# Expert results gathered back inside self attention, self attention's batches in one block, and shared experts among the routed tiles

## The chip, the cores and the metric

The kernel runs on one core of one Trainium2 chip. The metric is the device time of one execution in microseconds (us), here the median of three runs. The engines are TensorE (PE, its weight loads PEld), VectorE (DVE), ScalarE (ACT), GpSimd (POOL) and SyncE (SP, which only issues DMAs here).

## The reference, cut to what matters

A two-layer decoder on x of 4 batches x 512 tokens x 256 features. Six stages follow one another; every stage adds its result to x. The change touches the third and the fourth:

```python
x = x + _L0_attn_ref(_layernorm(x), ...)        # ssm
x = x + _L0_xattn_ref(_layernorm(x), ctx, ...)  # gather_attn
x = x + _L0_ffn_ref(_layernorm(x), ...)         # moe
x = x + _L1_attn_ref(_layernorm(x), ...)        # self_attn
x = x + _L1_xattn_ref(_layernorm(x), ctx, ...)  # cross_attn
x = x + _L1_ffn_ref(_layernorm(x), ...)         # peer

# moe: 64 experts, 8 per token, and shared experts that every token passes
h = silu(einsum('th,ehi->tei', x, Wg)) * einsum('th,ehi->tei', x, Wu) * coef[:, :, None]
moe_out = einsum('tei,eih->th', h, Wd)
shared = silu(x @ SWg) * (x @ SWu) @ SWd
return moe_out + shared

# self_attn: 16 heads of 16, causal, a learnt bias by distance
att = softmax(where(causal, -inf, q @ k.T / 4 + bias))
return (att @ v).reshape(B, T, C) @ proj_w.T + proj_b
```

## The kernel before

x lies in SBUF throughout (`x_res`, 16 tiles of 128 tokens, 4 tiles per batch). Each stage is a function; a stage loads its weights with `load_block`, ends in a barrier, and waits inside are semaphore waits written by hand, so every engine does its work in the order of the code.

**moe_stage.** After the routing, tokens are sorted by expert into 192 tiles of 128 slots. One block then runs the routed loop over 96 pairs of tiles. POOL gathers the tokens of a tile with an indirect DMA (`moe_xg`, L1904); SP loads the expert of a tile, 384 KB, into one of 8 slots (`moe_weights`, L2026; it waits until the slot's tile is done) and stores the results of a pair to HBM (`y_rows_scratch`, L2036). PE turns (L1929), multiplies by gate and up (L1945) and down (L1956). Only after the last pair come the shared experts: eight units of gate and up over 512 tokens (L1976) with ACT's silu (L2015) and DVE's product (L2078), then the down products (L1984) that DVE adds to x (L2083). Last comes the combine: for each of 16 x tiles and each of its 8 experts POOL gathers 128 result rows from `y_rows_scratch` (L1913, a ring `moe_back` of 8 buffers) and DVE adds them to x times the token's weight (L2091): 128 gathers and 128 additions, each addition waiting for the last.

**self_attn_stage.** `load_block` (11 DMAs), then a block that builds the bias slab: DVE sums the embedding and writes `sa_rows`, SP stores it and loads it back skewed (`sa_flipped`), PE flips 16 heads (L1039) and ACT copies them (`sa_slab`, L1046). Then a hardware loop over the 4 batches, each iteration a block with a barrier at its end. An iteration begins with its head: DVE's normalisation (L127 to L135, with a power on POOL, L152), PE's transposes (L162), ACT's copies (L173), projections q (L1069), k (L1074), v (L1080), and `sa_v` from DVE (L1213). Then come 16 units, u = 4q + g, for query tile q and head group g. Causality makes a unit of q work on q + 1 key tiles, so units 0 to 3 are small and 12 to 15 large. Per unit: four score products (L1093, PSUM banks 0 to 3, one set), DVE adds the bias and finds the row top (L1226, `sa_probs`), ACT's exponential (L1178), PE turns the four (L1106), ACT and DVE store two each (`sa_pT`, L1187 and L1236), PE multiplies by v two units later (L1119). Six, seven and eight units after a tile's first unit come its denominators (L1130), their inverse (L1248, L1250, L1138) and the output projection (L697), added to x by DVE (L706). The iteration ends with a tail in which only these last steps of tile 3 are left.

Of the kernel before, what the change touches and what calls it, by code (L numbers as in the profile page):

```python
# [14 lines left out]
P = 128  # L15
# [11 lines left out]
G = 4  # L27
# [932 lines left out]
def self_attn_stage(core, w, scratch):  # L960
    nc = core.nc
    ps, sem = core.ps, core.sem
    with ExitStack() as ctx:
# [22 lines left out]
        v = sb("v", [P, QT, H, STRIP])  # L986
# [7 lines left out]
        heads_T = sb("heads_T", [P, G, P])  # L994
        stats = sb("stats", [P, QT, 6])
# [16 lines left out]


        with nc.Block() as block:
            @block.vector
            def _(dve):
                dve.memset(v[:, :, :, DH:DH + 1], 1.0)
                dve.memset(v[:, :, :, DH + 1:STRIP], 0.0)
                dve.tensor_scalar(b_qn[:, :], b_q[:, :], -DH ** -0.5, None, ALU.mult)
                dve.tensor_reduce(tab[:, :, :], emb[:, :, :, :], AX.X, ALU.add).then_inc(sem("tab_ready"), 1)  # L1020
                dve.memset(rows[:, T:SLAB], -NEG)
                dve.wait_ge(sem("tab_turned"), 1)
                dve.tensor_scalar(rows[:, T - RELK:T], ps[0:H, 0, 0:RELK], -1.0, None, ALU.mult)
                dve.tensor_scalar(rows[:, 0:T - RELK],
                                  ps[0:H, 0, 0:1].broadcast_to([H, T - RELK]), -1.0, None, ALU.mult)\
                    .then_inc(sem("rows_ready"), 1)

            @block.tensor
            def _(pe):
                pe.wait_ge(sem("tab_ready"), 1)  # L1030
                for a in range(RELK // P):
                    last = pe.transpose(ps[0:H, 0, a * P:(a + 1) * P], tab[:, a, :], core.ident[:, :])
                last.then_inc(sem("tab_turned"), 1)

                pe.wait_ge(sem("slab_loaded"), 16)
                for h in range(H):
                    if h >= 6:
                        pe.wait_ge(sem("slab_ready"), h - 5)
                    pe.matmul(ps[:, 1 + h % 6, :], flip[:, :], flipped[:, h, :], start=True, stop=True)\  # L1039
                      .then_inc(sem("slab_flipped"), 1)  # L1040

            @block.scalar
            def _(act):
                for h in range(H):
# [3 lines left out]
            @block.sync  # L1048
            def _(sp):
                sp.wait_ge(sem("rows_ready"), 1)  # L1050
                sp.dma_start(scratch, rows[:, :]).then_inc(sem("rows_stored"), 16)
                sp.wait_ge(sem("rows_stored"), 16)

                sp.dma_start(flipped[:, :, :], bass.AP(scratch.tensor, scratch.offset,
                                                       [[1, P], [SLAB, H], [1, T]]))\
                  .then_inc(sem("slab_loaded"), 16)
                sp.wait_ge(sem("slab_loaded"), 16)
        core.fresh()

        NU = QT * G  # L1060
        with nc.Fori(0, B) as b:
            with nc.Block() as block:
                @block.tensor
                def _(pe):
                    norm_pe(core, pe, xn)
                    pe.wait_ge(sem("xT_ready"), KC)
                    for g in range(G):
                        for c in range(KC):
                            last = pe.matmul(ps[:, 4 + g, :], w_q[:, c, g * P:(g + 1) * P], xT[:, c, :],  # L1069
                                             start=(c == 0), stop=(c == KC - 1))  # L1070
                        last.then_inc(sem("q_ready"), 1)
                    for g in range(G):
                        for c in range(KC):
                            last = pe.matmul(ps[:, g, :], w_k[:, c, g * P:(g + 1) * P], xT[:, c, :],  # L1074
                                             start=(c == 0), stop=(c == KC - 1))
                        last.then_inc(sem("k_ready"), 1)
                    pe.wait_ge(sem("q_stored"), G)
                    for q in range(QT):
                        for c in range(KC):
                            last = pe.matmul(ps[:, 4 + q // 2, (q % 2) * D:(q % 2 + 1) * D],  # L1080
                                             xT[:, c, q * P:(q + 1) * P], w_v[:, c, :],
                                             start=(c == 0), stop=(c == KC - 1))
                    last.then_inc(sem("v_ready"), 1)
                    pe.wait_ge(sem("k_stored"), G)

                    def scores(u):

                        q, g = divmod(u, G)
                        if u:
                            pe.wait_ge(sem("scores_read"), G * u)  # L1090
                        for j in range(G):
                            s = slice(STRIP * j, STRIP * (j + 1))
                            last = pe.matmul(ps[:, j, 0:(q + 1) * P], qT[s, g, q * P:(q + 1) * P],  # L1093
                                             kT[s, g, 0:(q + 1) * P], start=True, stop=True)
                        last.then_inc(sem("scores_ready"), 1)

                    def turn(u, j):

                        i = G * u + j
                        pe.wait_ge(sem("probs_ready"), i + 1)  # L1100
                        if i == 0 or i == 1:
                            pe.wait_ge(sem("v_stored"), 1)
                        else:
                            pe.wait_ge(sem("pT_act") if j % 2 == 0 else sem("pT_dve"), i // 2)
                        for k in range(u // G + 1):
                            last = pe.transpose(ps[:, 4 + j % 2, k * P:(k + 1) * P],  # L1106
                                                probs[:, i % PR, k * P:(k + 1) * P], core.ident[:, :])
                        last.then_inc(sem("p_turned"), 1)

                    def sum_values(u):  # L1110

                        q, g = divmod(u, G)
                        pe.wait_ge(sem("pT_act"), 2 * u + 2)
                        pe.wait_ge(sem("pT_dve"), 2 * u + 2)
                        if g == 0 and q:
                            pe.wait_ge(sem("sums_copied"), q)
                        for k in range(q + 1):
                            for j in range(G):
                                last = pe.matmul(ps[STRIP * j:STRIP * (j + 1), 6, g * P:(g + 1) * P],  # L1119
                                                 v[:, k, G * g + j, :], pT[:, (G * u + j) % PR, k * P:(k + 1) * P],  # L1120
# [1520 lines left out]
```

## Time and profile before

| | us |
|---|---|
| median of three runs | 3344.43 (3343.83 to 3346.7) |
| the profiled execution, device time | 3356.41 |
| its span, first to last instruction | 3354.5 |
| routed loop, first gather to last y store landed | 1124.2 to 1541.4 |
| shared experts after it | 1537.6 to 1581.0 |
| the rest of the combine | 1581.0 to 1734.0 |
| self attention's loads and slab | 1735.4 to 1780.6 |
| its four batches | 1780.6 to 2190.8 |

The profile counts time from the span's start. A page of it gives busy time per engine, the span in 40 slices, DMA queues, the chain of work that ended last, and groups of instructions; the trace answers closer questions: busy time in stretches, waits by pair of engines, and instructions in order of time. "PEclk" is TensorE's granted clock as a share of full speed: 1.00 is 2.4 GHz and 0.50 is 1.2 GHz.

### The profile page before, as it was taken

What the parts mean: (1) busy time and instruction counts of PE and PEld (TensorE: products, weight loads), DVE (VectorE), ACT (ScalarE), POOL (GpSimd) and SP (SyncE); (2) the same over time, 40 slices, a digit from 0 to 9 for tenths busy, and PEclk for the clock granted to TensorE, in tenths of its full rate; (3) what the DMA queues carried; (4) which work ended last, traced back from release to release, by engine and by line L of the source; (5) the groups of instructions that cost most, each with busy time, mean ns of one, the idle gap of its engine ahead of it and who ended that gap; (6) DMA issues with size and microseconds to landing.
All of it is one profiled execution on the core that took longest, in us unless ns stands there. A gap on an engine that the chain in (4) does not pass through costs nothing. (4 is left out here: it accounts for less than half of the span.)

```text
span 3354.5 us, 55175 instructions
## 1 busy us (share of the span) xinstructions
PE 2512.6 (75%) x21854; PEld 1944.3 (58%) x21854; DVE 1789.3 (53%) x4137; ACT 944.2 (28%) x1784; POOL 1159.2 (35%) x827
## 2 busy tenths in 40 slices
PE   4889898768744788877008888929996597979797
PEld 2567676545544677765004555616664486868796
DVE  2677767633447544323323456502324797887964
ACT  2674655222320122211005445502221111112010
POOL 0779788800000355432740000000000344445463
PEclk9999999888967999989558888859997798989898
DMA  3010101010000599993340000050200000000000
GB/s 109 1 51 1 51 1 51 1 67 27 13 26 13 185 349 328 325 236 109 105 143 8 2 2 2 1 223 4 75 1 0 1 3 2 2 2 2 2 2 27
DMA packets 100590, 214.05 MB, mean 64 GB/s; under 512 B 14708, under 2 KB 55928, under 8 KB 97912
## 3 DMA queue, kind: packets, MB, share of 16 engines
q1 hardware_dynamic: 78776, 151.95, 13.0%
q0 software_dynamic: 16528, 53.17, 5.8%
q10 hardware_dynamic: 5040, 5.47, 0.5%
q8 instruction: 177, 2.90, 0.4%
q14 instruction: 69, 0.57, 0.1%
HBM read 181.01 MB, written 29.53 MB: 63 GB/s over the span
## 5 line engine op out<-in xcount | busy, mean ns | idle before, releaser
L2360 POOL TENSOR_TENSOR pr_hot_w<-pr_hot_tile,pr_w_parts 128x512 bf16<-128x512 bf16 x192 | 324.5, 1715 | 259.2 <-DVE pr_hot_tile L2443 259.2
L550 DVE TENSOR_TENSOR_SCAN ssm_h<-ssm_dA,ps 128x1024 f32<-128x1024 f32 x128 | 290.8, 2280 | 142.8 <-PE ps L256 120.3
L525 POOL TENSOR_TENSOR ssm_h<-ssm_h,ssm_c_all 128x1024 f32<-128x1024 f32 x128 | 309.7, 2419 | 156.2 <-DVE ssm_h L550 155.9
L1904 POOL DMA_INDIRECT moe_xg<-x_rows_scratch,moe_token_row x192 | 189.6, 987 | 303.9 <-PE ps L1929 167.6
L256 PEld LDWEIGHTS ps<-ssm_diag_b,ssm_uT 128*128 128x128 f32 x2048 | 253.8, 197 | 59.2 <-issue 43.5
L2231 PE MATMUL ps<-pr_xT_old,pr_down 128*128 128x128 f32 x2048 | 251.0, 284 | 26.5 <-issue 16.9
L256 PE MATMUL ps<-ssm_diag_b,ssm_uT 128*128 128x128 f32 x2048 | 257.1, 280 | 11.3 <-DVE ssm_h L550 11.3
L2231 PEld LDWEIGHTS ps<-pr_xT_old,pr_down 128*128 128x128 f32 x2048 | 244.1, 199 | 34.3 <-issue 33.3
L1945 PE MATMUL ps<-moe_xgT,moe_weights 128*128 128x128 f32 x1536 | 206.1, 291 | 72.8 <-DMA moe_weights<-L_ffn_experts_dram 68.6
L1945 PEld LDWEIGHTS ps<-moe_xgT,moe_weights 128*128 128x128 f32 x1536 | 191.6, 203 | 86.9 <-issue 51.6
L2258 PE MATMUL ps<-pr_up,pr_act_h 128*128 128x256 f32 x1024 | 233.1, 390 | 9.4 <-DVE pr_act_h L2458 9.4
L2258 PEld LDWEIGHTS ps<-pr_up,pr_act_h 128*128 128x128 f32 x1024 | 199.4, 196 | 37.9 <-DVE pr_act_h L2458 9.9
L392 ACT ACTIVATE ssm_dA<-ssm_dt,ssm_a_neg 128x511 f32<-128x511 f32 x256 | 169.4, 712 | 134.6 <-DVE ssm_h L550 134.6
L2458 DVE TENSOR_TENSOR pr_act_h<-pr_act_h,ps 128x512 f32<-128x512 f32 x128 | 149.0, 1208 | 109.0 <-PE ps L2246 108.8
L267 PE MATMUL ps<-ssm_h,ident 128*128 128x512 f32 x256 | 141.7, 637 | 64.9 <-POOL ssm_h L531 64.7
L2048 DVE TENSOR_TENSOR moe_hid<-moe_gate,ps 128x256 f32<-128x256 f32 x96 | 40.5, 422 | 270.4 <-ACT moe_gate L2003 270.0
L531 POOL TENSOR_TENSOR ssm_h<-ssm_h 128x512 f32<-128x512 f32 x128 | 172.6, 1349 | 0.0
L2313 ACT ACTIVATE pr_act_h<-ps 128x512 f32<-128x512 f32 x128 | 76.5, 597 | 331.3 <-PE ps L2231 331.3
L1913 POOL DMA_INDIRECT moe_back<-y_rows_scratch,moe_slot_row x128 | 121.3, 948 | 97.7 <-issue 37.2
L2446 DVE TENSOR_TENSOR pr_hot_part<-pr_iota,pr_turned_old 128x2048 bf16<-128x2048 f32 x64 | 146.9, 2295 | 0.0
L2246 PE MATMUL ps<-pr_hot_w,pr_hot_part 64*128 64x32 bf16 x6144 | 88.6, 175 | 60.1 <-issue 50.3
L1178 ACT ACTIVATE sa_probs<-sa_probs,sa_top 128x128 f32<-128x128 f32 (+3 forms) x256 | 128.0, 552 | 16.9 <-DVE sa_top L1226 16.9
(333 smaller groups left out, 4500.8 us busy)
## 6 DMA issues: line engine op xcount, KB each, us to landing
moe_weights<-L_ffn_experts_dram SPq DMA_DIRECT2D x192, 384.0 KB, 6.1
y_rows_scratch<-moe_y SPq DMA_DIRECT2D x96, 256.0 KB, 6.6
ssm_c_all<-xdbl_scratch SPq DMA_DIRECT2D x16, 1024.0 KB, 4.7
ga_cT<-ctx_T_dram SPq DMA_DIRECT2D x4, 1601.0 KB, 6.7
ca_cT<-ctx_T_dram SPq DMA_DIRECT2D x4, 1601.0 KB
ca_cN<-ctx_dram SPq DMA_DIRECT2D x4, 1536.0 KB
sa_flipped<-rel_rows_scratch SPq DMA_DIRECT2D x1, 4096.0 KB, 12.9
pr_down<-L_ffn_down_T_dram POOLq DMA_DIRECT2D x1, 4096.0 KB, 19.4
```

Source lines behind the costliest of these rows:

```text
L256: last = pe.matmul(ps[:, HS * (s % 2) + i, q * P:(q + 1) * P], uT[:, d, q, :], diag_b[:, HS * part + i, q, :], start=True, stop=True)
L392: last = act.activation(dA[:, s % RING, i, 1:T], dt[:, b % 2, d, 1:T], ACT.Exp, scale=a_neg[:, d, HS * part + i:HS * part + i + 1])
L525: pool.tensor_tensor(hs, hs, c_all[:, HS * part:HS * (part + 1), :], ALU.mult)\
L531: pool.tensor_tensor(h[:, s % RING, 0, :], h[:, s % RING, 0, :], h[:, s % RING, 1, :], ALU.add)\
L550: dve.tensor_tensor_scan(h[:, s % RING, :, :].rearrange("p s t -> p (s t)"), dA[:, s % RING, :, :].rearrange("p s t -> p (s t)"), ps[:, HS ...
L1904: pool.indirect_dma_start(xg[:, i % RX, :], None, x_rows[:, :], bass.IndirectOffsetOnAxis(ap=token_row[:, i:i + 1], axis=0))\
L1945: last = pe.matmul(ps[:, 2 + u % 2, n * P:(n + 1) * P], weights[:, (2 * u + a) % RW, (m * KC + c) * FF:(m * KC + c + 1) * FF], xgT[:, u % ...
L2231: last = pe.matmul(ps[:, 2 + n % 2, i * P:(i + 1) * P], down[:, c, ED * n + i, :], xT_old[:, c, q * P:(q + 1) * P], start=(c == 0), stop=( ...
L2258: last = pe.matmul(ps[:, 1, (q % 2) * D:(q % 2 + 1) * D], act_h[:, q % 2, i, :], up[:, i, :], start=(i == 0), stop=(i == ET - 1))
L2360: last = pool.tensor_tensor(hot_w[:, r % 2, part, :, :], hot_tile[:, r % 2, :, :], w_parts[:, part, q, c * CG:(c + 1) * CG].unsqueeze(2) . ...
L2446: dve.tensor_tensor(hot_part[:, r % 2, :, :], iota[:, :].unsqueeze(1).broadcast_to([P, CG, P]), turned_old[:, 0, q, cols].unsqueeze(2).bro ...
L2458: dve.tensor_tensor(hs, hs, ps[:, weight_bank(r, a), :].rearrange("p (t i) -> p t i", i=ET), ALU.mult).then_inc(sem("weighted"), 1)
```

## The change

1. `moe_stage` no longer combines. Its block ends when the last y store has landed. `slot_row` and `coef8` now live outside it.
2. The shared experts are issued inside the routed loop: one unit of gate and up in every seventh pair from pair 0 (eight units), one down product of two x tiles in every fourth pair from pair 59 (eight).
3. `self_attn_stage` gathers. POOL issues 32 gathers for batch 0, then its power, then 32 for batch 1, and so on. DVE adds the 32 of batch 0 behind the slab's set-up and before the first normalisation; those of batch b + 1 in units 0 to 10 of batch b, three a unit (two in unit 10). The normalisation of batch b + 1 stands in units 12 (variances) and 13.
4. The slab's block and the four iterations become one block, unrolled, with no barrier. A batch's head stands in its unit 0, between the last steps of the batch before; `sa_v` has two buffers.

```diff
 # moe, DVE
-                for n in range(NT * TOPE):
-                    t, k = divmod(n, TOPE)
-                    dve.wait_ge(sem(f"back_{n % RC}_loaded"), 16 * (n // RC + 1))
-                    if n:
-                        dve.wait_ge(sem("added"), n)
-                    dve.scalar_tensor_tensor(out=core.x[:, t, :], in0=back[:, n % RC, :], scalar=coef8[:, t, k:k + 1],
-                                             in1=core.x[:, t, :], op0=ALU.mult, op1=ALU.add)\
-                        .then_inc(sem("added"), 1)
 # moe, PE
+        SH_EVERY = 7
+        DOWN_FROM = SH_EVERY * NSH * B + 3
                 for n in range(NP + 2):
                     if n < NP:
                         turn(n)
                     if 0 <= n - 1 < NP:
                         gate_up(n - 1)
+                    if n % SH_EVERY == 0 and n // SH_EVERY < NSH * B:
+                        shared_unit(n // SH_EVERY)
                     if 0 <= n - 2 < NP:
                         down(n - 2)
+                    if n >= DOWN_FROM and (n - DOWN_FROM) % 4 == 0 and (n - DOWN_FROM) // 4 < NT // 2:
+                        shared_down((n - DOWN_FROM) // 4)
 # self_attn, POOL
+                for b in range(B):
+                    for n in range(PER_BATCH * b, PER_BATCH * (b + 1)):
+                        t, k = divmod(n, TOPE)
+                        if n >= RC:
+                            pool.wait_ge(sem("added"), n - RC + 1)
+                        pool.indirect_dma_start(back[:, n % RC, :], None, y_rows[:, :],
+                                                bass.IndirectOffsetOnAxis(ap=slot_row[:, t, k:k + 1], axis=0))\
+                            .then_inc(sem(f"back_{n % RC}_loaded"), 16)
+                    pool.wait_ge(sem("var_ready"), b + 1)
+                    pool.tensor_tensor(rstd[:, :], rstd[:, :], core.neg_half[:, 0:QT], ALU.pow)\
+                        .then_inc(sem("rstd_ready"), 1)
 # self_attn, DVE
+                for n in range(PER_BATCH):
+                    add_expert(n)
+                variances(0)
+                normalise(0)
+                dve.wait_ge(sem("slab_ready"), H)
+                for s in range(UNITS + 5):
+                    b, u = divmod(s, NU)
...
+                    if b + 1 < B:
+                        for m in range(3 * u, min(3 * u + 3, PER_BATCH)):
+                            add_expert(PER_BATCH * (b + 1) + m)
+                        if u == NORM_AT:
+                            variances(b + 1)
+                        if u == NORM_AT + 1:
+                            normalise(b + 1)
 # self_attn, PE
+                for s in range(UNITS + 5):
+                    b, u = divmod(s, NU)
+                    begins = u == 0 and b < B
+                    if begins:
+                        turn_x(b, 0)
+                        turn_x(b, 1)
+                    elif s < UNITS:
+                        scores(s)
...
-        with nc.Fori(0, B) as b:
-            with nc.Block() as block:
```

What moved on VectorE in the first units of a batch. `sa_probs,sa_top<-ps,sa_slab` is the bias and top of one head, `sa_pT` a stored transpose. Before, units 0 and 1 of an iteration:

```order
L1226 ISA sa_top 128x1
L1226 ISA sa_probs,sa_top<-ps,sa_slab 128x128
L1226 ISA sa_top 128x1
L1236 COPY sa_pT<-ps 128x128
L1226 ISA sa_probs,sa_top<-ps,sa_slab 128x128
```

The same place now, the end of unit 0 and the start of unit 1, and the end of unit 1:

```order
L1321 ISA sa_top 128x1
L1276 SCALAR_TENSOR_TENSOR x_res<-sa_back,coef,x_res 128x256 x3
L1321 ISA sa_probs,sa_top<-ps,sa_slab 128x128
L1321 ISA sa_top 128x1
L1321 ISA sa_probs,sa_top<-ps,sa_slab 128x128
L1321 ISA sa_top 128x1
L1331 COPY sa_pT<-ps 128x128
L1321 ISA sa_probs,sa_top<-ps,sa_slab 128x128
L1321 ISA sa_top 128x1
L1321 ISA sa_probs,sa_top<-ps,sa_slab 128x128
L1321 ISA sa_top 128x1
L1331 COPY sa_pT<-ps 128x128
```

Three additions of the next batch's expert rows stand between the last rows of one unit and the first of the next.

TensorE where one batch ends and the next begins; an f32 product of one row here is two instructions in the trace, a transpose one. Before, the end of the iteration and, after the branch, the head at the loop's start:

```order
L697 MATMUL ps<-sa_w_o,sa_heads_T 128x256 x4
L1119 MATMUL ps<-sa_pT,sa_v 32x128 x16
L1130 MATMUL ps<-sa_spread,sa_sums_T 128x4 x4
L1138 MATMUL ps<-ident,sa_inv_den 128x128 x4
L697 MATMUL ps<-sa_w_o,sa_heads_T 128x256 x4
L1062 UNCONDITIONAL_BRANCH
L1061 REGISTER_ALU
L1061 COMPARE_AND_BRANCH
```

Now, the end of batch 0 and the start of batch 1:

```order
L1123 MATMUL ps<-ident,sa_inv_den 128x128 x4
L1043 MATMUL ps<-ident,sa_xn 128x128 x8
L1090 MATMUL ps<-ident,sa_probs 128x128 x8
L1054 MATMUL ps<-sa_xT,sa_w_q 128x512 x6
L1104 MATMUL ps<-sa_pT,sa_v 32x128 x16
L1090 MATMUL ps<-ident,sa_probs 128x128 x8
L1054 MATMUL ps<-sa_xT,sa_w_q 128x512 x2
L1054 MATMUL ps<-sa_xT,sa_w_k 128x512 x8
L1064 MATMUL ps<-sa_w_v,sa_xT 128x256 x8
L1079 MATMUL ps<-sa_kT,sa_qT 128x128 x4
L1132 MATMUL ps<-sa_w_o,sa_heads_T 128x256 x4
```

The projections of the next batch stand between the transposes of the last unit, and the last tile's denominators follow in units 2 to 4 of the next batch.

TensorE in the routed loop. Before, its end and the shared experts:

```order
L1929 MATMUL ps<-ident,moe_xg 128x128 x4
L1945 MATMUL ps<-moe_xgT,moe_weights 128x128 x8
L1956 MATMUL ps<-moe_weights,moe_hid 128x256 x2
L1945 MATMUL ps<-moe_xgT,moe_weights 128x128 x8
L1956 MATMUL ps<-moe_weights,moe_hid 128x256 x4
L1976 MATMUL ps<-moe_xT_all,moe_shared 128x512 x32
L1984 MATMUL ps<-moe_shared,moe_s_hid 128x256 x32
```

Now, one of the eight pairs that carry a unit:

```order
L2057 MATMUL ps<-ident,moe_xg 128x128 x4
L2073 MATMUL ps<-moe_xgT,moe_weights 128x128 x8
L2095 MATMUL ps<-moe_xT_all,moe_shared 128x512 x4
L2084 MATMUL ps<-moe_weights,moe_hid 128x256 x2
L2057 MATMUL ps<-ident,moe_xg 128x128 x4
```

Four of the 32 gate and up products stand between a pair's gate and up and the down product of the pair before.

## Rows read from the trace of the kernel before

**Rows 1.** The page's 40 slices of the span: busy share in tenths.

```profile
PE   4889898768744788877008888929996597979797
POOL 0779788800000355432740000000000344445463
```

**Rows 2.** Stretches: length, busy us PE, PEld, DVE, ACT, POOL, PEclk, DMA share, GB/s.

```profile
1140.00:1320.00 180.00, 154.63 (x1134) 141.09 (x1134) 75.19 (x130) 46.06 (x94) 95.14 (x95) 0.99 0.97 335
1400.00:1537.60 137.60, 99.71 (x632) 89.83 (x631) 30.06 (x54) 25.27 (x52) 40.23 (x43) 0.89 0.93 240
```

**Rows 3.** TensorE's waits, 1140 to 1320: us in total, times, longest us.

```profile
PE ps L1945 <- DMA moe_weights<-L_ffn_experts_dram: 23.6, 18, 2.9
```

**Rows 4.** Instructions in time: start us, us, engine, line, what [idle before]; one routed pair.

```profile
1390.24 0.60 PE L1929 MATMUL ps<-ident,moe_xg 128*128 128x128 f32 x4
1393.40 0.60 PE L1929 MATMUL ps<-ident,moe_xg 128*128 128x128 f32 x4
```

**Rows 5.** In time: shared experts, the first and the last gathers and additions.

```profile
1537.63 27.63 PE L1976 MATMUL ps<-moe_xT_all,moe_shared 128*128 128x512 f32 x64
...
1541.40 0.95 POOL L1913 DMA_INDIRECT moe_back<-y_rows_scratch,moe_slot_row  x1 [28.68 <-DMA y_rows_scratch<-moe_y]
...
1542.65 0.95 POOL L1913 DMA_INDIRECT moe_back<-y_rows_scratch,moe_slot_row  x1 [0.30 <-issue]
...
1566.11 14.08 PE L1984 MATMUL ps<-moe_shared,moe_s_hid 128*128 128x256 f32 x64 [0.85 <-DVE moe_s_hid L2078]
...
1580.95 5.78 DVE L2091 SCALAR_TENSOR_TENSOR x_res<-moe_back,moe_coef,x_res 128x256 f32<-128x256 f32 x10
...
1730.73 0.95 POOL L1913 DMA_INDIRECT moe_back<-y_rows_scratch,moe_slot_row  x1 [0.30 <-issue]
...
1733.52 0.48 DVE L2091 SCALAR_TENSOR_TENSOR x_res<-moe_back,moe_coef,x_res 128x256 f32<-128x256 f32 x1 [0.86 <-DMA moe_back<-y_rows_scratch,moe_slot_row]
```

**Rows 6.** The stretch of the combine, columns as in rows 2.

```profile
1581.00:1734.00 153.00, 0.00 (x0) 0.00 (x0) 61.97 (x128) 0.00 (x0) 113.73 (x120) 0.50 0.36 103
```

**Rows 7.** In time: self attention's first work and its first two normalisations.

```profile
1745.70 0.11 DVE L1017 MEMSET sa_v<- 128x64 f32 x1 [11.69 <-PEq L75]
1780.64 1.41 DVE L127 BATCH_NORM_STATS2 sa_stats<-x_res 128x6 f32 x4 [31.81 <-PEq L75]
...
1884.65 1.38 DVE L135 TENSOR_SCALAR sa_xn<-x_res,sa_mv,sa_rstd 128x256 f32 x4 [1.13 <-POOL sa_rstd L152]
1886.07 1.23 DVE L653 TENSOR_TENSOR x_res<-x_res,sa_b_o 128x1024 f32 x1
```

**Rows 8.** In time, PE: denominators, inverse, last units, projection, v, first scores of batches.

```profile
1844.87 1.06 PE L1138 MATMUL ps<-ident,sa_inv_den 128*128 128x128 f32 x8
...
1859.60 0.95 PE L1130 MATMUL ps<-sa_spread,sa_sums_T 128*128 128x4 f32 x8
...
1865.41 1.04 PE L1106 MATMUL ps<-ident,sa_probs 128*128 128x128 f32 x8
...
1868.32 1.89 PE L697 MATMUL ps<-sa_w_o,sa_heads_T 128*128 128x256 f32 x8
1870.14 1.08 PE L1119 MATMUL ps<-sa_pT,sa_v 128*32 128x128 f32 x32
...
1907.33 3.62 PE L1080 MATMUL ps<-sa_w_v,sa_xT 128*128 128x256 f32 x16
1910.88 0.50 PE L1093 MATMUL ps<-sa_kT,sa_qT 32*128 32x128 f32 x8
...
2118.84 0.50 PE L1093 MATMUL ps<-sa_kT,sa_qT 32*128 32x128 f32 x8
```

**Rows 9.** Stretches of batch 0, units 0-3, 4-7, 8-10; columns as in rows 2.

```profile
1806.34:1814.96 8.62, 6.53 (x61) 3.42 (x61) 6.13 (x38) 5.56 (x20) 0.00 (x0) 0.77 0.00 0
1814.96:1829.55 14.59, 14.59 (x126) 9.10 (x125) 9.65 (x43) 10.24 (x28) 0.00 (x0) 0.67 0.01 2
1829.55:1841.70 12.15, 11.75 (x130) 7.98 (x129) 9.64 (x32) 8.71 (x20) 0.00 (x0) 1.00 0.01 1
```

More of the change, by code:

```diff
@@ L994, in self_attn_stage @@
         heads_T = sb("heads_T", [P, G, P])
+        back = sb("back", [P, RC, D])
         stats = sb("stats", [P, QT, 6])
@@ L1011, in self_attn_stage @@
         ])
-        with nc.Block() as block:
[L1015 to L1026, printed above, removed]
+        NU = QT * G
@@ new lines, in project_qk @@
+                def project_qk(b, e):
+                    if e == 0:
+                        pe.wait_ge(sem("xT_ready"), KC * (b + 1))
+                    if e >= 4:
+                        pe.wait_ge(sem("qk_stored"), QK * b + e - 3)
+                    wt, g = (w_q, e) if e < G else (w_k, e - G)
+                    for c in range(KC):
+                        last = pe.matmul(ps[:, (2 + e) % 4, :], wt[:, c, g * P:(g + 1) * P], xT[:, c, :],
+                                         start=(c == 0), stop=(c == KC - 1))
+                    last.then_inc(sem("qk_ready"), 1)
@@ L1030, in _, with project_out @@
+                def project_out(t):
+                    pe.wait_ge(sem("heads_T_ready"), t + 1)
+                    for g in range(G):
+                        last = pe.matmul(ps[:, 7, 0:D], heads_T[:, g, :], w_o[:, g, :], start=(g == 0), stop=(g == G - 1))
+                    last.then_inc(sem("projected"), 1)
                 pe.wait_ge(sem("tab_ready"), 1)
@@ new lines, in _ @@
+                act.wait_ge(sem("bias_scaled"), 1)
+                for s in range(UNITS + 2):
+                    b, u = divmod(s, NU)
+                    begins = u == 0 and b < B
+                    if begins:
+                        copy_xT(b, 0)
+                        copy_xT(b, 1)
+                        if s:
+                            store_turned(s - 1, 0)
+                        for e in range(3):
+                            store_qk(b, e)
+                        if s:
+                            store_turned(s - 1, 2)
+                        for e in range(3, QK):
+                            store_qk(b, e)
+                        for j in range(G):
+                            weights(s, j)
+                    else:
+                        for half in range(2):
+                            if s - 1 < UNITS:
+                                store_turned(s - 1, 2 * half)
+                            if s < UNITS:
+                                weights(s, 2 * half)
+                                weights(s, 2 * half + 1)
+                    if s >= 5 and (s - 5) % G == 0:
+                        copy_sums((s - 5) // G)
```

552 lines of the change are left out of this document (303 added, 249 removed).

## The prediction

> **What bounds the kernel now.** I read the page's slices first, then busy time by stretches, then instructions in order of time around the two stages. The slices show one hole in TensorE's row in the middle of the run, two slices of 84 us with 0, and GpSimd at work in part of it [rows 1]. The stretch of it says what it is: in 153 us TensorE does nothing, GpSimd is busy 114 us and VectorE 62 [rows 6]. This is the combine. A gather keeps GpSimd 0.95 us and the next starts 0.30 us later [rows 5], so 128 gathers at 1.25 us set its length and the additions only follow. Before it TensorE works alone for 43 us on the shared experts [rows 5]. In the routed loop the 16 DMA engines are the bound: their share is 0.97 over 180 us, and TensorE waits 23.6 us for weights [rows 2, 3]. In self attention's units no single engine is: TensorE is busy 6.5 of 8.6, 14.6 of 14.6 and 11.8 of 12.2 us in three stretches of a batch [rows 9], and between two batches it works off a tail and a head.
>
> The sum is made against the profiled execution, 3356.4 us (span 3354.5). It is 12 us above the median of 3344.4; I take the difference that comes out of it off the median.
>
> **Shared experts in the routed loop.** The 64 and 64 instructions of the shared experts took 27.6 and 14.1 us [rows 5], 41.7 together. A unit of gate and up is an eighth of the first, 3.45 us, one in seven pairs. 1134 instructions in 180 us at 24 a pair are 47 pairs, 3.81 us each [rows 2]; TensorE alone can do a pair in 3.16 us [rows 4]. So seven pairs leave it 7 x 0.65 = 4.6 us, and 3.45 fit. The eight down products cost 1.76 us each in a later part of the loop, where TensorE is busy only 100 of 138 us [rows 2]. What covers the work is the DMA bound; loads of up to four pairs are outstanding, so a pause of 3.5 us should not empty the queues. At the loop's start, where the first unit precedes the first expert product and the clock is still low, I allow 3 us, and 1 us for queues that run short. Taken: +4, between 0 and 15; all of 41.7 is a rival.
>
> **The combine leaves the path.** The stage now ends when the last y store has landed, which is what the first gather waited for, at 1541.4 us; it ended with the last addition at 1734.0 [rows 5]. With the 4 us: 1541.4 + 4 - 1734.0 = **-188.6 us**.
>
> **Batch 0's additions come back.** Self attention's first normalisation began 34.9 us after the first work of its set-up [rows 7]. Now 32 gathers come first: 31 x 1.25 + 0.95 = 39.7 us, and the last addition ended 2.3 us after the last gather's 0.95 us [rows 5]: 42.0. The slab, the loads and the additions (0.58 us each, ten in 5.78) hide behind it. **+7.1 us.** For the first head I add 2 us: TensorE has stood idle for longer before it and may be at 1.2 GHz for more of it, and the first scores now wait for `sa_v`.
>
> **No barrier between batches.** From first scores to first scores three batches took 2118.84 - 1806.34 = 312.5, 104.2 us each; the last unit's own place in batch 0 ends at 1865.41, 59.1 us after its start [rows 8, 9]. What TensorE must still do before the next first scores: the last transposes and two sums of values, 1865.41 to 1868.32 and 1.08, 4.0; tile 3's denominators, inverse and projection, 0.95 + 1.0 + 1.85 = 3.8; eight transposes at about 0.22, 1.8; 32 instructions of q and k at 0.43 (27.63/64), 13.8; v 3.6 [rows 5, 8]; and 0.9 for copies of k and v that the scores wait for. Together 27.9, a period of 87.0. Three times 17.2 less: **-51.5 us**. This drops the normalisation, the load of ScalarE's table and the low clock at the head, since TensorE no longer stops there.
>
> **The additions in the units.** 32 additions of 0.58 us are 18.5 us on VectorE per batch, 12 in units 0 to 3, 12 in 4 to 7, 8 in 8 to 10: 6.9, 6.9 and 4.6 us. VectorE's idle time there is 8.62 - 6.13 = 2.5, 14.59 - 9.65 = 4.9 and 12.15 - 9.64 = 2.5 us [rows 9]. If all of it can be filled, the units grow by 4.4 + 2.0 + 2.1 = 8.5; if none, by 18.5. The additions stand where VectorE had ended a unit and waited for the next scores, so what is behind them in its queue is the next four bias rows, and behind those the next scores (one set of banks) and ScalarE. Most of the idle time lies just there, so I take 11.2, a quarter of the way. Three batches carry them: **+33.6 us** (25 to 56). GpSimd keeps up: 32 gathers are 40 us, eight are ready when a batch begins, and units 0 to 10 last 35.4 + 11.2 = 46.6 us.
>
> **The normalisations in units 12 and 13.** 2.0 us and 1.38 + 1.23 = 2.6 us on VectorE [rows 7]; units of four key tiles leave it under 1 us idle each. Taken +2.8 per batch, **+8.4 us** (0 to 14). The power on GpSimd stands behind that batch's gathers and is hidden by unit 12.
>
> **Sum:** -188.6 + 7.1 + 2 - 51.5 + 33.6 + 8.4 = -189.0 us, 3344.4 - 189.0 = **3155 us**.
>
> **A rule that speaks against it.** Gathers that ran beside busy DMAs and few VectorE instructions now run beside units in which VectorE is busy 72% [rows 9]. The Trainium skill, SBUF — State Buffer, section Who interferes with whom, says that VectorE in a mode with two ports shuts GpSimd out while GpSimd writes descriptors; its example is a transfer of 620 ns that takes 3100. A fivefold 0.95 us would be a gather every 5.0 us and, by the sum under rival 4, some 3495 us. Against it stands that the combine's gathers kept their 1.25 us beside the same additions from first to last [rows 5, 6]; the units read their sources from PSUM mostly, and only the normalisation and one small copy go from SBUF to SBUF.
>
> **Rivals.**
> 1. *The units become VectorE's.* The additions find none of the idle time, and TensorE, paused in every small unit, stays at the lower clock for longer than the stretch where it now shows 0.67 [rows 9]. 3 x (18.5 - 11.2) = 22, and 5 for norms and clock: 3182 us. For it: VectorE, TensorE and ScalarE hand each unit on in a chain. Against: VectorE's idle time is where the additions stand.
> 2. *They fill it.* 3 x (8.5 - 11.2) = -8 and the norms hidden, -8: 3139 us.
> 3. *The shared experts are not hidden.* TensorE's 86% in the routed loop is its bound after all, and a late TensorE frees weight slots late: +41.7 in place of +4: 3193 us. Against: its waits for weights.
> 4. *Slower than before: gathers can't be issued beside VectorE.* If the gather's pitch is p, batch 0 waits 32p - 40 more and each later batch 24p - 46.6 (eight are made ahead), in sum 104p - 180. It takes back 189 us at p = 3.55, slower from there. If a gather's 0.95 us advanced only while VectorE stands (28% of the units), p would be 0.95/0.28 + 0.3 = 3.7 and the time 3155 + 205 = 3360 us. Nothing in the rows shows such a pitch.
>
> **Chances.** The forecast (3143 to 3168) 0.50, rival 1 0.17, rival 2 0.13, rival 3 0.10, rival 4 0.03, and 0.07 for more than one of the small terms at the same end. The likeliest is 3155. The range reaches from every term at its low end, 3344 - 188.6 - 4 + 7 - 51.5 + 25 = 3132, less 10 for stretches at low clock that may vanish (units 4 to 7 of batch 3 and the tails), to rival 3 and a little over: 3122 to 3196. About 0.2% is what a measurement of this kernel can tell from no change. Only rival 4 is not faster: faster 0.96, within 0.2% 0.01, slower 0.03.
>
> **What would show it.** Routed loop: the span from first gather to last y store stays within 5 us of 417, with TensorE's waits for weights near zero in its first half. Set-up: first normalisation 42 us after VectorE's first work. Batches: first scores to first scores of 87 + 11 + 3 = 101 us where additions are carried (104.2 before), and about 76 us from the last batch's first scores to the end of it. Gathers: pitch 1.25 us where the ring is free, VectorE hardly ever waiting for `sa_back`. Wrong would be the sum if batch periods exceeded 108 us, or the loop grew by over 15.

## The result and the profile after

| | before | after |
|---|---|---|
| median, us | 3345.56 (3343.83 to 3362.45, 4 runs) | 3168.05 (3159.22 to 3173.77, 4 runs) |
| ratio | | 0.9456 [0.9415, 0.9497] |
| profiled execution, us | 3356.41 | 3162.55 |
| its span, us | 3354.5 | 3160.8 |

By the medians the change gives 177.5 us, by the profiled executions 193.9. The prediction was 3155, from 3122 to 3196. All medians here and below are of executions in the chip's faster state; of the changed kernels' executions one, of m2b_after_down, fell into a slower one (3345 us, mean granted clock 0.785) and is left out.

The page's slices of the changed kernel, to be held against rows 1:

```profile
PE   4889898858873588887478889289983978969797
POOL 0678788930000044443252330000000553544453
```

The two empty slices of TensorE's row are gone. A dip is left where batch 0's gathers stand, and GpSimd is busy in each slice of self attention that carries gathers.

**The routed loop.** Stretches, columns as in rows 2, and below them the waits of PE and SP from 1140 to 1320:

```profile
1140.00:1320.00 180.00, 160.84 (x1080) 137.14 (x1078) 73.57 (x127) 46.30 (x93) 86.01 (x87) 0.99 0.92 310
1320.00:1400.00 80.00, 71.22 (x496) 64.01 (x497) 31.35 (x55) 19.24 (x40) 37.99 (x40) 0.98 0.94 324
```
```profile
PE ps L2073 <- DMA moe_weights<-L_ffn_experts_dram: 15.8, 17, 2.5
PE ps L2073 <- ACT moe_xgT L2131: 2.7, 4, 0.8
```
```profile
SPq L2163 <- PE ps L2084: 49.8, 35, 5.4
```

Of the 1080 instructions a pair has 24 and every seventh pair 8 more of the shared experts: 42.9 pairs, 4.19 us each, where rows 2 had 3.81. TensorE is busy 0.89 of the time and still waits for weights, while the transfers' share has fallen from 0.97 to 0.92, so neither looks to be at its limit; r1_slots12 below tests it. SP waits for a tile's buffer to come free. From the first gather (1121.3) to self attention's first load (1554.3) the loop takes 433.0 us. Before, first gather to last y store took 417.2, and 1.4 more passed from the last addition to the first load: 418.6, so +14.4. The 417.2 is one profile; u1_unroll below runs the same expert stage and took 408.5.

**Set-up.** Instructions in order of time: start, us, engine, line, what, and the idle time before.

```profile
1564.32 0.69 DVE L1355 TENSOR_REDUCE sa_tab<-sa_emb 128x32 f32<-128x512 f32 x1 [13.30 <-PEq L75]
1564.92 0.95 POOL L1259 DMA_INDIRECT sa_back<-y_rows_scratch,slot_row  x1 [38.39 <-POOLq L75]
...
1566.17 0.94 POOL L1259 DMA_INDIRECT sa_back<-y_rows_scratch,slot_row  x1 [0.30 <-issue]
...
1606.45 0.48 DVE L1276 SCALAR_TENSOR_TENSOR x_res<-sa_back,coef,x_res 128x256 f32<-128x256 f32 x1 [0.73 <-DMA sa_back<-y_rows_scratch,slot_row]
1606.97 1.40 DVE L1283 BATCH_NORM_STATS2 sa_stats<-x_res 128x6 f32<-128x256 f32 x4
```

The pitch of the gathers is 1.25 us as in rows 5, and the normalisation follows VectorE's first work by 42.65 us. Rows 7 had 34.9.

**A boundary.** TensorE from the last unit of batch 0 to the first scores of batch 1, to be held against rows 8:

```profile
1706.72 5.42 PE L1054 MATMUL ps<-sa_xT,sa_w_q 128*128 128x512 f32 x12
1712.07 1.08 PE L1104 MATMUL ps<-sa_pT,sa_v 128*32 128x128 f32 x32
1713.08 1.09 PE L1090 MATMUL ps<-ident,sa_probs 128*128 128x128 f32 x8
1714.01 1.88 PE L1054 MATMUL ps<-sa_xT,sa_w_q 128*128 128x512 f32 x4
1715.73 7.03 PE L1054 MATMUL ps<-sa_xT,sa_w_k 128*128 128x512 f32 x16
1722.60 3.62 PE L1064 MATMUL ps<-sa_w_v,sa_xT 128*128 128x256 f32 x16
1727.09 0.50 PE L1079 MATMUL ps<-sa_kT,sa_qT 32*128 32x128 f32 x8 [0.88 <-DVE sa_v L1308]
```

TensorE stands still for 0.88 us in all of it. First scores come at 1634.08, 1727.09, 1826.06 and 1924.82: periods of 93.0, 99.0 and 98.8 us, where before had 104.5, 103.7 and 104.3.

**The units.** Stretches of units 0 to 3, 4 to 7 and 8 to 10 of batch 0 (rows 9), and unit 0 and 1 in time:

```profile
1634.08:1644.53 10.45, 7.65 (x61) 3.89 (x61) 8.72 (x46) 5.89 (x21) 6.46 (x7) 0.67 0.24 67
1644.53:1661.19 16.66, 15.04 (x125) 9.15 (x124) 14.47 (x55) 10.35 (x27) 12.70 (x14) 0.69 0.36 104
1661.19:1676.39 15.20, 12.07 (x129) 7.97 (x128) 13.43 (x41) 9.09 (x19) 4.16 (x5) 1.00 0.17 50
```
```profile
1635.49 1.66 DVE L1276 SCALAR_TENSOR_TENSOR x_res<-sa_back,coef,x_res 128x256 f32<-128x256 f32 x3
1635.63 0.50 PE L1079 MATMUL ps<-sa_kT,sa_qT 32*128 32x128 f32 x8 [1.05 <-DVE sa_top L1321]
...
1637.07 0.28 DVE L1321 CUSTOM_DVE_ANT_0 sa_probs<-ps,sa_slab 128x128 f32<-128x128 f32 x1
```

The scores of unit 1 are begun at 1635.63, and VectorE, which needs them 0.7 us later, gets to them at 1637.07, behind the third addition. Against rows 9 the three stretches grew by 1.83, 2.07 and 3.05 us, 7.0 in sum.

Between the two profiles the time divides so:

| part | predicted | after |
|---|---|---|
| routed loop to self attention's first load | +4 | +14.4 |
| combine off the path (after a loop of equal length) | -192.6 | -192.6 |
| load to first normalisation (batch 0's gathers) | +7.1 | +7.5 |
| first head | +2 | +1.4 |
| three periods: boundaries, additions, norms | -9.5 | -21.8 |
| last batch, to the next stage's first load | 0 | +2.2 |
| all stages ahead of the loop, all behind self attention | 0 | -4.8 |
| sum | -189.0 | -193.7 |

### The profile page after: what moved, and what is told of

It is laid out like the page before. It is cut to its first block and busy times, and to the rows that moved or that the text cites. A ratio compares the mean times of both kernels' runs of the same rounds, so it can differ in the third digit from the quotient of the medians.

```text
span 3160.8 us, 55073 instructions
## 1 busy us (share of the span) xinstructions
PE 2485.8 (79%) x21854; PEld 1931.3 (61%) x21854; DVE 1777.3 (56%) x4141; ACT 942.3 (30%) x1781; POOL 1163.8 (37%) x827
## 5 line engine op out<-in xcount | busy, mean ns | idle before, releaser
L2073 PE MATMUL ps<-moe_xgT,moe_weights 128*128 128x128 f32 x1536 | 199.5, 285 | 59.6 <-DMA moe_weights<-L_ffn_experts_dram 53.0
L1259 POOL DMA_INDIRECT sa_back<-y_rows_scratch,slot_row x128 | 127.4, 995 | 157.5 <-DVE x_res L1276 89.9
L1090 PE MATMUL ps<-ident,sa_probs 128*128 128x128 f32 x640 | 113.2, 299 | 33.4 <-DVE sa_pT L1331 20.0
```

The source lines that it names most:

```text
L2073: last = pe.matmul(ps[:, 2 + u % 2, n * P:(n + 1) * P], weights[:, (2 * u + a) % RW, (m * KC + c) * FF:(m * KC + c + 1) * FF], xgT[:, u % ...
```

## The experiments

Each of the prediction's terms is a theory of its own, and the runs take single terms out. The kernels of a group ran on one chip with the kernel before (3349.56 us median in the first group, 3350.28 in the second, 3350.49 in the third). "Loop" is from first gather to self attention's first load, in one profile.

### The changed kernel again, and two kernels that leave a part out

a0_after is the changed kernel as it is.

> The changed kernel itself, beside the others of this call. Theory and rivals alike: 3160 to 3174 us, routed loop (first gather to last y store landed) 432 us, periods from first scores to first scores 93, 99, 99 us, last batch 75 us.

3165.89 us, ratio 0.9446 [0.9403, 0.9489]; loop 429.5; periods 91.4, 98.6, 98.6.

s1_no_adds leaves out the gathers and additions of batches 1 to 3:

```diff
-                        for m in range(3 * u, min(3 * u + 3, PER_BATCH)):
-                            add_expert(PER_BATCH * (b + 1) + m)
```

> The gathers and additions of batches 1 to 3 are left out (batch 0 keeps its own), everything else is the changed kernel. It measures what the 96 additions cost in the units. Theory (their VectorE time beyond its idle time is on the path, about 9 us a batch, and the normalisation about 3): periods fall from 93, 99, 99 to about 85, 90, 90 and the kernel by 25 us. Rival (they fit the idle time): by under 8 us. Rival (all 18.5 us a batch count): by over 50 us.

3133.97 us, ratio 0.9358 [0.9326, 0.9390]. Periods 83.6, 85.7 and 85.6: against a0_after the additions cost 7.8, 12.9 and 13.0 us, 33.7 together (33.6 were predicted), and the kernel without them is 32 us faster. What they do is seen in batch 1's units 0 to 3 and 4 to 7, here:

```profile
1715.79:1726.05 10.26, 9.57 (x117) 7.00 (x117) 6.21 (x41) 6.77 (x23) 0.00 (x0) 1.00 0.00 1
1726.05:1739.14 13.09, 12.66 (x133) 8.55 (x132) 10.10 (x44) 9.25 (x25) 0.00 (x0) 1.00 0.01 3
```

and in the changed kernel:

```profile
1727.09:1741.63 14.54, 11.70 (x117) 8.16 (x117) 10.12 (x50) 6.79 (x23) 8.55 (x9) 0.83 0.23 66
1741.63:1760.16 18.53, 13.77 (x133) 8.81 (x132) 15.16 (x56) 9.69 (x25) 12.37 (x13) 0.95 0.31 88
```

The two stretches are 9.7 us longer with additions. TensorE is busy 3.2 us more for the same instructions, at a granted clock of 0.83 and 0.95 in place of 1.00, and idle 6.5 us more. So most of the price is idle time and about a third is clock. Batch 0 of s1_no_adds, and units 0 to 3 of its batch 2:

```profile
1632.20:1639.92 7.72, 6.30 (x60) 3.42 (x60) 5.00 (x37) 5.56 (x20) 0.00 (x0) 0.78 0.00 0
1639.92:1653.51 13.59, 13.41 (x125) 8.40 (x125) 9.55 (x43) 10.12 (x28) 0.00 (x0) 0.75 0.01 1
1801.46:1812.72 11.26, 10.53 (x117) 7.84 (x117) 6.26 (x41) 6.78 (x23) 0.00 (x0) 0.91 0.01 2
```

In batch 0 the additions make TensorE busy 3.0 us more and idle only 2.8 us more. Batches 1 and 2 pay more because of idle time, then, and not because of the clock. A likely reason is that in batch 0 TensorE runs at 0.67 to 0.78 with additions or without, and more of VectorE's work passes beside it; no run tests that. The third row shows that 1.00 is not what a kernel without additions always gets in these units: batches 2 and 3 of this run had 0.91 and 0.90.

m1_no_shared leaves out the shared experts (units, down products and their additions):

```diff
-                    if n % SH_EVERY == 0 and n // SH_EVERY < NSH * B:
-                        shared_unit(n // SH_EVERY)
...
-                        shared_down((n - DOWN_FROM) // 4)
```

> The shared experts are left out altogether; everything else is the changed kernel. It measures what they cost inside the routed loop. Theory (they pause TensorE, TensorE frees weight slots late, the DMA queues run short): the loop falls from 432 to about 417 us and the kernel by about 15 us. Rival (the loop of the changed kernel is longer for another reason, from run to run or by the position of the stage): the loop stays at 428 us or more. Rival of full cost: the loop falls by 40 us.

3143.61 us, ratio 0.9379 [0.9344, 0.9414]; loop 412.8, 17 to 20 us under the two profiles of the changed kernel. The medians are 22 us apart. So the shared experts cost some 20 of their 41.7 us: neither hidden (+4) nor laid bare (+41.7).

### Where the shared experts stand in the loop

m2_after_down issues a unit behind the down product of the pair, so that the buffer of a tile is freed ahead of it:

```diff
-                    if n % SH_EVERY == 0 and n // SH_EVERY < NSH * B:
-                        shared_unit(n // SH_EVERY)
                     if 0 <= n - 2 < NP:
                         down(n - 2)
+                    if n % SH_EVERY == 0 and n // SH_EVERY < NSH * B:
+                        shared_unit(n // SH_EVERY)
```

> Same work, only TensorE's order in the routed loop changes: a shared unit comes after the down product of the pair before, not ahead of it, so that product is no longer 3.6 us late and its two weight slots are freed on time. Theory (late slots): the loop falls from 432 to 420 to 426 us. Rival (it is TensorE's time that counts, wherever it stands): the loop stays at 432.

3160.77 us, ratio 0.9436 [0.9404, 0.9469]; loop 416.7. The median could not tell it from a0_after, the profile seemed to. It was run again, the same kernel:

> A second look at the changed kernel with the unit of the shared experts behind the down projection of the pair, not ahead of it, since its loop was 416.7 us in one profile (changed kernel 433.0, 429.5; 426.4 to 434.3 in the four others with the unit ahead) and its median only 5 us lower, with the intervals overlapping. Theory of late buffers: the loop is again 415 to 420, and the median 10 us or more under 3166. Rival, that the one profile was chance: the loop is within 426 to 434 and the median within 5 us of 3166.

3162.82 us, ratio 0.9436 [0.9410, 0.9462]; loop 429.0, and 432.3 in c1_head_down below, which has the same order. The 416.7 did not come again in either, and the expectation of the first run, 420 to 426, missed. With it falls the idea that one late release of a buffer is what matters. It is also a warning on loops of single profiles: with eight buffers nine profiles of kernels that have the shared experts in the loop gave 416.7 to 434.3, eight of them 426.4 or more.

m3_late moves the units to pairs 52, 55, ... 73 and the down products to pairs 81, 83, ... 95:

```diff
-        SH_EVERY = 7
-        DOWN_FROM = SH_EVERY * NSH * B + 3
+        SH_FROM = 52
+        SH_EVERY = 3
+        DOWN_FROM = 81
```

> Same work; the eight shared units stand in every third pair from pair 52, the downs in every second from pair 81, where many tiles are empty and TensorE has more idle time. Theory (late weight slots hurt only while the queues deliver at 350 GB/s): the loop falls from 430 to 415 to 420 us. Rival (it is the pauses, wherever they stand): the loop stays near 430.

3161.79 us, ratio 0.9429 [0.9395, 0.9463]; loop 426.4: nearer the rival. Late in the loop they are no cheaper than spread over it; other places were not tried.

### The gathers, and the unrolling alone

g1_upfront gathers and adds all 128 ahead of the first normalisation:

```diff
-                for n in range(PER_BATCH):
+                for n in range(PER_BATCH * B):
                     add_expert(n)
```

> All 128 gathers and additions stand ahead of the first normalisation; one block, unrolled, no additions in the units. It undoes the part 'a batch ahead'. Theory: 96 gathers at 1.25 us more in the set-up, +120, and periods as without additions, -34: +86 us, about 3252 us. Rival (gathers in the units are what is slow): under +60 us.

3254.02 us, ratio 0.9701 [0.9664, 0.9738]. The gathers of this kernel and those of the changed kernel (ns least, median, most; first and last start), in this order:

```profile
L1259 POOL DMA_INDIRECT sa_back<-y_rows_scratch,slot_row x128: 942/946/1200, 1566.8 to 1726.3; - x128
```
```profile
L1259 POOL DMA_INDIRECT sa_back<-y_rows_scratch,slot_row x128: 942/952/1912, 1564.9 to 1863.1; - x128
...
  DVE x_res L1276: 90.3, 31
  POOLq L75: 38.4, 1
  issue: 29.2, 97
  DMA sa_back<-y_rows_scratch,slot_row: 22.2, 26
```

159.5 us for 127 steps is 1.256 us. The 96 gathers of later batches put 120 us on the path (173.6 us from load to normalisation against 53.4) and free the units of 32.7; the kernel is 88 us slower than a0_after. Beside the units the median gather was hardly longer (952 ns), though three took 1879 to 1912. The rows below it are what VectorE and GpSimd waited for at this tile: GpSimd stood mostly because all eight buffers were full. VectorE's 22.2 us of waiting for rows all lie ahead of the first normalisation; in the units it never waited for one.

u1_unroll is the kernel before with only self attention unrolled; shared experts and combine are where they were:

```diff
-        with nc.Fori(0, B) as b:
-            with nc.Block() as block:
...
+                for s in range(UNITS + 5):
+                    b, u = divmod(s, NU)
```

> The kernel before (combine and shared experts in the expert stage as they were) with only self attention in one block, unrolled, without barriers, the next normalisation in units 12 and 13. Theory: periods from 104 to about 84 to 86 us, last batch +3, kernel 3350 - 55 = 3293 us. Rival (my working ahead of the run: a period of 87 + 3): -40, 3310 us.

3287.04 us, ratio 0.9802 [0.9771, 0.9833]: -63 us. Its first scores:

```profile
1793.24 0.50 PE L1078 MATMUL ps<-sa_kT,sa_qT 32*128 32x128 f32 x8 [0.88 <-DVE sa_v L1290]
...
1875.15 0.50 PE L1078 MATMUL ps<-sa_kT,sa_qT 32*128 32x128 f32 x8 [0.88 <-DVE sa_v L1290]
...
1960.70 0.50 PE L1078 MATMUL ps<-sa_kT,sa_qT 32*128 32x128 f32 x8 [0.88 <-DVE sa_v L1290]
...
2046.23 0.50 PE L1078 MATMUL ps<-sa_kT,sa_qT 32*128 32x128 f32 x8 [0.88 <-DVE sa_v L1290]
```

Periods 81.9, 85.6 and 85.5, 59.5 us less than the three of before, and 6.0 less from load to first scores. Its expert stage is that of the kernel before, line for line, and yet first gather to last y store took 408.5 us, 8.7 less than in the profile of before.

### Two edits for a faster kernel, and what they show

s2_head moves sixteen of a batch's additions beside the transposes and projections that TensorE works through from unit 15 to the next first scores, where VectorE has little to do; the others go two a unit into units 4 to 11:

```diff
+                        if b + 1 < B:
+                            for m in range(8):
+                                add_expert(PER_BATCH * (b + 1) + m)
...
+                            for m in range(8, 16):
+                                add_expert(PER_BATCH * (b + 1) + m)
...
-                        for m in range(3 * u, min(3 * u + 3, PER_BATCH)):
+                        for m in range(16 + 2 * (u - 4), 16 + 2 * (u - 3)) if 4 <= u < 12 else ():
```

> Same work; of a batch's 32 additions 16 stand in the head of the batch before (8 ahead of the last stored transpose, 8 ahead of sa_v), where VectorE waits for the projections, and 16 in units 4 to 11, two each. Theory (an addition costs where it stands between two units, and nothing where VectorE waits for the projections): periods fall from 91, 99, 99 to about 88, 92, 92 and the kernel by 15 to 20 us. Rival (TensorE's lower clock after the head costs the time, not VectorE's): periods fall by under 2 us each.

3141.43 us, ratio 0.9377 [0.9344, 0.9410], 24 us under a0_after, more than the 15 to 20 expected. Periods 86.2, 89.8, 88.2: the additions cost 9.3 us in place of 33.7 (11.4 and 11.9 in the two later kernels that place them so). Batch 1's units 0 to 3:

```profile
1720.36:1730.62 10.26, 9.57 (x117) 6.98 (x117) 6.22 (x41) 6.78 (x23) 1.19 (x2) 1.00 0.12 34
```

That is s1_no_adds's 10.26 us, at the full clock. Where the changed kernel's batch 1 pays 4.3 us for twelve additions in units 0 to 3, 5.4 for twelve in 4 to 7 and 3.0 for eight in 8 to 10, this one pays 0, then 1.8 for eight and 1.3 for six. So sixteen are nearly free beside the head, and two a unit cost less each than three. The run changes the place and the number at once and does not separate them.

r1_slots12 is the changed kernel with twelve weight buffers:

```diff
-RW = 8
+RW = 12
```

> The changed kernel with twelve buffers for the routed experts' weights in place of eight (48 KB more of a partition's memory at most; nothing else). Theory: shared experts lengthen the routed loop because the buffer of a tile comes free late when a shared unit stands ahead of the down projection, so that the weights' queues run short; with four more buffers a late release starves nothing: transfers in the stretch 1140 to 1320 back to a share of 0.97 (0.90 to 0.92 in the changed kernel, 0.97 before), the loop from first gather to the load of self attention 414 to 419 us (433.0 and 429.5 in two profiles of the changed kernel, 412.8 without the shared experts), the kernel's median about 12 us under the changed kernel's. Rival, TensorE's own time: the shared experts' 41.7 us of TensorE come in where TensorE is 0.89 busy, and no buffer helps: the loop stays at 426 to 434. Rival, the gathers of rows take their share of the transfers' time: also 426 to 434, with a transfer share of 0.97.

3124.36 us, ratio 0.9319 [0.9296, 0.9342], 42 us under a0_after; loop 386.8. The expectation, 12 us and a loop of 414 to 419, missed by a factor of three: its theory gave back only what the shared experts had added. Its stretches, and then SP's and TensorE's waits over the whole loop of the changed kernel and over its own:

```profile
1140.00:1320.00 180.00, 180.00 (x1274) 159.09 (x1273) 81.94 (x142) 53.84 (x108) 100.98 (x103) 1.00 1.01 366
1320.00:1400.00 80.00, 80.00 (x601) 75.52 (x600) 36.68 (x64) 23.55 (x48) 45.59 (x48) 1.00 1.03 369
```
```profile
SPq L2163 <- PE ps L2084: 128.0, 75, 9.8
...
PE ps L2073 <- DMA moe_weights<-L_ffn_experts_dram: 53.0, 39, 4.3
```
```profile
SPq L2163 <- PE ps L2084: 45.1, 41, 4.9
...
PE ps L2073 <- DMA moe_weights<-L_ffn_experts_dram: 23.2, 10, 5.8
```

TensorE does not stop once in these 260 us (its 23.2 us of waits come later); a pair takes 180 / (1274 / 25.14) = 3.55 us, shared experts included, less than the 3.81 us that a pair took before without them. The loop is 32 us shorter than that of the kernel before, which has no shared experts in it. So the transfers were not at their limit at 335 GB/s and a share of 0.97: they moved 366. What limited the loop was how much was on order. SP may ask for a tile only when a buffer is free, and with eight it waited 128 us for that. From 1140 to 1320 the loads of weights in the kernel before, the changed kernel and this one were (count, size, median us from issue to landing):

```profile
moe_weights<-L_ffn_experts_dram SPq DMA_DIRECT2D x94, 384.0 KB, 5.9
moe_weights<-L_ffn_experts_dram SPq DMA_DIRECT2D x86, 384.0 KB, 5.8
moe_weights<-L_ffn_experts_dram SPq DMA_DIRECT2D x99, 384.0 KB, 7.5
```

Count times median over 180 us estimates how many tiles were on order at a time: 3.1, 2.8 and 4.1. And since TensorE never stops here, it is now the bound of this stretch.

c1_head_down joins s2_head and m2_after_down; c2_head_down_slots is c1_head_down with twelve buffers.

> Two edits together: sixteen of a batch's additions beside the normalisation and the projections of the batch ahead (two per unit in units 4 to 11 for the rest), and the shared unit behind the down projection. The two lie in different stages, so the gains should add: 24 us from the first (3141.4 against 3165.9) and 5 to 15 from the second: 3127 to 3137. Rival, that the second is worth nothing: 3141.

> The two edits of the kernel before this one in the list and twelve buffers for the routed experts' weights. Theory of late buffers: the unit behind the down projection and more buffers mend the same thing, so little is left for the third edit: loop 412 to 417, kernel 0 to 5 us under the one with two edits. Rival, that TensorE's own time sets the loop: no difference at all.

c1_head_down: 3142.26 us, ratio 0.9373 [0.9352, 0.9394]; loop 432.3. The rival held: the order of unit and down product is worth nothing, as m2b_after_down said. c2_head_down_slots: **3097.61 us**, ratio 0.9247 [0.9225, 0.9269]; loop 384.6, periods 85.6, 91.3, 89.8. The expectation for it missed: the two edits don't mend the same thing, since the first of them mends nothing. The gains of s2_head and r1_slots12 add, 24 and 42 against 68 measured; within this group of runs the four buffers alone gave 44.7. The kernel beats the changed one by some 70 us.

## Why the prediction was right or wrong, point by point

The time was inside the range and 13 us above the forecast by the medians. By the terms two of six were off, by some 10 and 14 us in opposite directions, and that made the sum look better than its parts: so near a total was partly luck. Of the signs it named, the set-up's 42 us (42.65), the last batch's 76 (76.0 to the next stage's first load) and a VectorE that never waits for rows in the units held. A loop within 5 us of 417 and a TensorE that hardly waits for weights did not, and the periods, 93.0, 99.0 and 98.8, came in under the 101 named.

- **What bounds the loop: wrong.** "In the routed loop the 16 DMA engines are the bound" read a share of 0.97 as a limit. r1_slots12 moved 9% more per second on the same engines. The right reading was there to be had: TensorE waits for weights while SP waits for a free buffer, in the loop of the kernel before 103.5 us:

```profile
SPq L2025 <- PE ps L1956: 103.5, 74, 9.2
```

- **Shared experts in the loop, +4 (0 to 15): under-sized, and "loads of up to four pairs are outstanding, so a pause of 3.5 us should not empty the queues" is the step that failed.** A buffer is taken until its tile's down product, so four of the eight hold the pair in gate and up and the pair before it, and by the estimate above about three tiles were on order, not four pairs. The changed kernel's two profiles give +14.4 and +10.9 against the loop before, 9 more against u1_unroll's, m1_no_shared 17 to 20 for the shared experts themselves, and the transfers' share fell with TensorE's pauses. Rival 3 had slots freed late, at double the size, and put it down to TensorE as the bound. That it is the number of buffers and not the one product ahead of a down product, r1_slots12 and m2b_after_down show together.
- **The combine off the path: right**, the -192.6 us as worked out.
- **Batch 0's gathers, +7.1, and the head, +2: right**, +7.5 and +1.4; 42.65 us for a predicted 42.
- **Boundaries, -51.5: under-sized.** s1_no_adds's periods are 57.6 us under those of before with the normalisations of units 12 and 13 in them. In the trace these lengthen the two units by 1.2 and 1.5 us (8.4 predicted for three batches, 8.1 measured), so the boundaries gave 65.7. Two things were left out. Tile 3's last steps, 3.8 us a batch, were counted in full. They stand in units 1 to 4 of the next batch, and units 0 to 7 of batches 0 to 2 took 69.6 us in sum in s1_no_adds and 69.4 before: 11.4 us that were not paid. And from the last unit's first scores to the next batch's took 28.1 us in the mean (50.1 before), 29.0 by the prediction's parts without those steps: 2.7 more over three batches. Why the steps cost nothing is in part the clock: behind a barrier, in the kernel before, batch 1's units 0 to 3 were granted 0.63 and units 4 to 7 0.75; in s1_no_adds units 0 to 3 had 0.90 to 1.00 behind its three heads without one, and did 117 instructions in place of 61. The kernel before:

```profile
1910.88:1920.29 9.41, 7.44 (x61) 3.87 (x60) 6.30 (x38) 5.66 (x20) 0.00 (x0) 0.63 0.00 0
1920.29:1933.88 13.59, 13.38 (x125) 8.40 (x124) 9.56 (x43) 10.13 (x28) 0.00 (x0) 0.75 0.01 1
```

- **Additions, +33.6 (25 to 56): right in size**, 33.7 and, against the changed kernel's own profile, 35.9, but in part by luck. The prediction took 11.2 from batch 0's rows for each batch; batch 0 pays 8 to 9 us and batches 1 and 2 pay 13 each, most of it idle time of TensorE. The clock, which only rival 1 mentions, is about a third of it in batch 1.
- **Normalisations, +8.4: right**, 8.1.
- **The rule on VectorE and GpSimd.** The Trainium skill, SBUF — State Buffer, section Who interferes with whom, has GpSimd shut out of descriptor writing while VectorE runs in a mode with two ports (the example of 620 and 3100 ns stands in that page's section A bandwidth-pool intuition that's wrong). No trace here shows an instruction's mode. The median gather beside the units took 0.95 us as in the combine; rival 4, and with it the only way to a slower kernel, had nothing for it. But three gathers of the changed kernel took 1.88, 1.90 and 1.91 us, and each was begun within 0.2 us of the start of one VectorE instruction, the addition of the projection's bias behind a normalisation:

```profile
1611.59 1.23 DVE L1300 TENSOR_TENSOR x_res<-x_res,sa_b_o 128x1024 f32<-128x1024 f32 x1
...
1611.76 1.88 POOL L1259 DMA_INDIRECT sa_back<-y_rows_scratch,slot_row  x1 [0.30 <-issue]
```

  All ten profiles of kernels with gathers in the units show three such gathers, behind the same three additions, 1.88 to 1.91 us each. So VectorE can hold a gather up, twofold here. Three a run cost nothing, as GpSimd waits for free buffers anyway.

Still open: what the kernel before would gain from twelve buffers, and what the shared experts cost in a loop that has them. Neither was run. Open too is the gap between 193.9 us by the profiles and 177.5 by the medians: the profiled execution of the kernel before lies 11 us above its median, and its loop was 8.7 us longer than the same loop in u1_unroll, which may be most of that.

## What to carry to other kernels

A DMA share near one says that transfers overlap, not that they are at their limit: look whether the issuing queue waits for a free buffer, and try more buffers before you count on the transfers to hide other work. When work is spread into another engine's idle time, put it first beside the longest unbroken stretches of TensorE, and put little of it between short units that wait for each other, where each piece leaves TensorE idle and can lower its clock as well. And a loop's length from one profile is one sample: two profiles of one kernel differed here by 12 us.

## What the runs showed of the hardware that was not expected

- Four more buffers raised the transfers from 335 GB/s (before) and 310 (changed kernel) to 366, at shares of 0.97, 0.92 and 1.01. The median from issue to landing of a 384 KB tile rose from 6.0 to 8.3 us over the loop meanwhile (the trace with twelve has this time for half of its tiles only): each waited longer, and more were on the way.
- An indirect gather of 128 rows costs GpSimd 0.95 us in the median and 0.30 us to the next, in the combine, ahead of self attention and inside its units alike, with VectorE busy 0.83 to 0.88 of the time in batch 0's units 0 to 10. Of the changed kernel's 128 gathers 14 took 1.09 to 1.21 us, and the three beside VectorE's 1.23 us addition of the bias to x 1.88 to 1.91.
- TensorE's granted clock in units 0 to 3 of batches 1 to 3: 0.63 to 0.77 where a barrier and a normalisation had stopped TensorE ahead of the head; 0.86 to 1.00 in all kernels where it had worked through and no addition stood in these units; 0.76 to 0.84 where it had worked through and three additions stood in each unit.
